# Attention probabilities turned by VectorE blocks and a trip through DRAM instead of by TensorE

## What was changed

The probabilities are laid out in blocks of 32 columns with the heads inside a block. VectorE turns each 32x32 block in place; four transfers for each chunk of up to two tiles write the blocks to a DRAM buffer (pieces of 512 bytes), and one transfer reads the chunk back, so that keys lie on partitions (pieces of 2 KB). The high half is now made by ScalarE and the low half by GpSimd, both from SBUF. Normalising moves from GpSimd to ScalarE. Scores and exponentials are made two slots ahead instead of one; the four heads' scores get a bank each, and the output product a bank of its own. Orders, fills and the places of weight splits change with it.

```diff
-SPLIT_AT = {(0, 0): [0, 1], (0, 3): [2], (1, 0): [3, 4, 5]}
-FILLS = [(2, 0, 2), (2, 0, 2), (2, 1, 2, 3), (3, 0, 1, 1, 3)]
+SPLIT_AT = {(0, 1): [0, 1], (0, 2): [2, 3], (0, 3): [4, 5]}
+FILLS = [(0, 2, 2), (2, 4, 2), (2, 4, 2), (0, 2, 2)]
+BLOCK = 32
+NB = P // BLOCK
...
-        s_bank = [PS[0], PS[1], PS[2], PS[0]]
-        pt_bank = [PS[3], PS[4]]
+        s_bank = PS[0:R]
+        o_bank = PS[4]
         ctx_bank = PS[5]
         A_, B_ = PS[6], PS[7]
+        turned = [nc.dram_tensor(f"turned{k}", ((3 + k) * NB, BLOCK, NB * P), F32) for k in range(2)]
...
+                def move_out(g, b, i, c):
+                    p, at = i % 2, slice(2 * c * NB, min(2 * c + 2, i + 1) * NB)
+                    sp.wait_ge(s_turned, pts(g, b, i) + min(2 * c + 2, i + 1))
+                    for a in range(NB):
+                        src = prob[p][a * BLOCK:(a + 1) * BLOCK, at, :, :].rearrange("k c h q -> k c (h q)")
+                        dst = turned[p][at, :, a * P:(a + 1) * P].rearrange("c k f -> k c f")
+                        sp.dma_start(dst, src).then_inc(s_out[c], 16)
+
+                def move_in(g, b, i, c):
+                    p, tiles = i % 2, slice(2 * c, min(2 * c + 2, i + 1))
+                    sp.wait_ge(s_out[c], 16 * NB * moved(g, b, i, c) + 16 * NB)
+                    src = turned[p][tiles.start * NB:tiles.stop * NB, :, :].rearrange("(j c) k f -> (c k) j f", c=NB)
+                    sp.dma_start(ptraw[p][:, tiles, :], src).then_inc(s_raw[c], 16)
+
+                def move(g, b, i, first=False):
+                    chunks = range(i // 2 + 1)
+                    for c in chunks:
+                        move_out(g, b, i, c)
+                    if not first:
+                        sp.wait_ge(s_acc, slot(g, b, i))
+                        sp.nop(nofuse=True)
+                    for c in chunks:
+                        if not first:
+                            sp.wait_ge(s_raw[c], 16 * moved(g, b, i, c) + c)
+                            sp.nop(nofuse=True)
+                        move_in(g, b, i, c)
...
# SyncE: at each slot, move(*following(g, b, i)); the group's weight loads stand between them
# TensorE, one slot
-                    score(0)
-                    turn(g, b, i, 0)
-                    score(1)
-                    if i >= 1:
-                        turn(g, b, i, 1)
...
+                    nxt = following(*following(g, b, i))
...
+                    score(0)
+                    score(1)
+                    fill(FILLS[i][0])
                     score(2)
+                    score(3)
+                    fill(FILLS[i][1])
+                    values(g, b, i, range(0, i + 1))
+                    fill(FILLS[i][2])
+                    output(g, b, i, rows)
# ScalarE
+                def normalise(g, b, i, h):
+                    if h % 2 == 0:
+                        act.wait_ge(s_rinv, slot(g, b, i) * 2 + (h // 2 + 1))
+                    p = prob[i % 2][:, 0:(i + 1) * NB, h, :]
+                    nc.scalar.activation(p, p, ACT.Copy, scale=rinv[:, i % 2, h:h + 1]).then_inc(s_prob, 1)
...
-                    nc.scalar.activation(pthi[:, j, :], pt_bank[j % 2][:, :], ACT.Copy).then_inc(s_pthi, 1)
+                    nc.scalar.activation(pthi[:, j, :], ptraw[i % 2][:, j, :], ACT.Copy).then_inc(s_pthi, 1)
...
+                    for j in range(i + 1):
+                        pt_high(g, b, i, j)
...
+                    if exists(nxt, last):
+                        for h in range(R):
+                            exponent(*nxt, h)
+                        for h in range(R):
+                            normalise(*nxt, h)
+                    next_weights()
...
+                    ctx_high()
# GpSimd
-                def normalise(g, b, i, h):
...
-                    nc.gpsimd.tensor_tensor(p, p, rinv[:, i % 2, h:h + 1].to_broadcast([P, (i + 1) * P]),
-                                            ALU.mult).then_inc(s_prob, 1)
+                def pt_low(g, b, i, j):
+                    pool.wait_ge(s_pthi, pts(g, b, i) + (j + 1))
+                    nc.gpsimd.tensor_tensor(ptlo[:, j, :], ptraw[i % 2][:, j, :], pthi[:, j, :].bitcast(F32),
+                                            ALU.subtract).then_inc(s_ptlo, 1)
# VectorE
-                def pt_low(g, b, i, j):
-                    dve.wait_ge(s_pthi, pts(g, b, i) + (j + 1))
-                    nc.vector.tensor_tensor(ptlo[:, j, :], pt_bank[j % 2][:, :], pthi[:, j, :].bitcast(F32),
-                                            ALU.subtract).then_inc(s_ptlo, 1)
+                def turn(g, b, i, j):
+                    if j == 0:
+                        dve.wait_ge(s_prob, slot(g, b, i) * R + R)
+                    p = rows_of(prob[i % 2])[:, j * R * P:(j + 1) * R * P]
+                    nc.vector.transpose(p, p).then_inc(s_turned, 1)
...
+                    if exists(nxt, last):
+                        for j in range(nxt[2] + 1):
+                            turn(*nxt, j)
...
+                    if exists(far, last):
+                        for h in range(R):
+                            maximum(*far, h)
+                        invert(*far, 0)
```

More of the change, by code:

```diff
@@ L227, in pts, with moved @@
                 return g * (2 * TRI[NT]) + (b * TRI[NT] + TRI[i])
+            def moved(g, b, i, c):
+                if c == 0:
+                    return slot(g, b, i)
+                return g * (SLOTS // 2) + (b * (NT // 2) + i - 2)
             def following(g, b, i):
@@ L238, in ahead, with exists @@
             def ahead(g, b, i, last):
[L241 to L244, removed]
+                if last and (b == 1 or i >= 2):
+                    return []
+                if i >= 2:
+                    return [(g + 1, b, k) for k in ((K_, QS[0]) if i == 2 else (V_,))]
                 gn, bn = (g, 1) if b == 0 else (g + 1, 0)
-                return {0: ([(gn, bn, V_, B_)], A_),
-                        1: ([(gn, bn, QS[1], B_)], A_),
-                        2: ([(gn, bn, QS[2], B_), (gn, bn, QS[3], A_)], B_)}[i]
+                return [(gn, bn, k) for k in ((QS[1],) if i == 0 else (QS[2], QS[3]))]
             def late(g, b, i, last):
-                if i == 0 and not (last and b == 1):
-                    return ((g, 1) if b == 0 else (g + 1, 0)) + (QS[0],)
-                if i == 3 and not (last and b == 1):
+                if i == 2 and not (last and b == 1):
                     return ((g, 1) if b == 0 else (g + 1, 0)) + (QS[3],)
-                return None
+                if i == 3 and not last:
+                    return (g + 1, b, QS[0])
+                return None
+            def exists(n, last):
+                return not last or n[0] < G
             def last_group(g):
@@ L326, in _ @@
                 with sp.Fori(0, G - 1) as g:
-                    loads(g)
+                    for b in range(B):
+                        for i in range(NT):
+                            if (b, i) == (0, 0):
+                                load_qkv(g)
+                            move(*following(g, b, i))
+                            if (b, i) == (0, 1):
+                                load_o(g)
                 sp.wait_ge(s_bo, 16 * B * NT)
@@ L354, in _ @@
-                for m in (6, 7):
-                    sp.wait_ge(t_xT, m - 5)
-                    x_load(m)
+                for b in range(B):
+                    for i in range(NT):
+                        if (b, i) == (0, 0):
+                            sp.wait_ge(s_wlo, G * ITEMS)
+                            sp.dma_start(baser[:, :, :], baseT.rearrange("(t p) n -> p t n", p=P)).then_inc(t_base, 16)
+                            sp.dma_start(gw[:, :, :], gateT.rearrange("(t p) n -> p t n", p=P)).then_inc(t_gw, 16)
+                            sp.dma_start(io8[:, :], iota8.broadcast_to([P, E])).then_inc(t_gw, 16)
+                        nxt = following(G - 1, b, i)
+                        if exists(nxt, True):
+                            move(*nxt)
+                        if (b, i) == (0, 1):
+                            sp.wait_ge(s_wolo, G * (R - 1))
+                            sp.wait_ge(s_wolo_pool, G)
+                            x_load(0)
+                            x_load(1)
+                            sp.dma_start(lar, loraAT.rearrange("(t p) n -> p t n", p=P)).then_inc(t_la, 16)
+                            sp.dma_start(lbr, loraB).then_inc(t_lb, 16)
+                        if (b, i) == (0, 3):
+                            sp.wait_ge(t_baselo, KT)
+                            x_load(2)
+                            sp.dma_start(bb, base_b.broadcast_to([P, HID])).then_inc(t_bb, 16)
+                            x_load(3)
+                        if (b, i) == (1, 0):
+                            sp.wait_ge(t_lalo, 1)
+                            x_load(4)
+                            sp.wait_ge(t_lblo, 1)
+                            x_load(5)
+                        if (b, i) == (1, 1):
+                            sp.wait_ge(t_xT, 1)
```

(97 more changed lines are left out.)

244 lines of the change are left out of this document (99 added, 145 removed).

## The program it belongs to

```python
mod = (_silu(L0_c) @ L0_wmod).reshape(L0_c.shape[0], 6, 1, -1)
h = _layernorm(x, axis=-1) * (1 + ca) + sa
# attention
q, k, v = h @ Wq + bq, h @ Wk + bk, h @ Wv + bv        # 32, 8 and 8 heads of 128
q, k = _rope(q, pos), _rope(k, pos)
scores = jnp.einsum('bgrsd,bgtd->bgrst', qg, k) / jnp.sqrt(jnp.float32(D))
scores = jnp.where(causal[None, None, None], scores, jnp.finfo(scores.dtype).min)
probs = jax.nn.softmax(scores, axis=-1)
ctx = jnp.einsum('bgrst,bgtd->bgrsd', probs, v)
x = x + ga * (ctx @ Wo + bo)
# linear layer with experts
h = _layernorm(x, axis=-1) * (1 + cb) + sb
x = x + gb * (h @ base_w.T + base_b + 2 * routed_lora(h))   # top 2 of 8 experts, rank 16
```

## Where the time went without the edit

| | before |
|---|---|
| time, median of 3 | 898.8 us (897.2 to 900.83) |
| profiled execution, its own time | 896.66 us |
| its span | 894.8 us |
| TensorE matmul busy | 853.8 us (95%) |
| VectorE busy | 624.9 us (70%) |
| ScalarE busy | 413.5 us (46%) |
| GpSimd busy | 516.6 us (58%) |
| DMA traffic | 38.68 MB, 15511 packets |
| granted TensorE clock, mean | 0.988 of full speed |

### Its profile

How to read it: one execution, slowest core, us unless ns; L and a number is a source line. 1 busy time by engine, 2 the same in 40 slices (tenths; PEclk the granted TensorE clock), 3 DMA queues, 4 the chain that set the end, 5 groups by cost and what they waited for, 6 DMA issues and landing times.

```text
span 894.8 us, 14603 instructions
## 1 busy us (share of the span) xinstructions
PE 853.8 (95%) x4352; PEld 694.8 (78%) x4352; DVE 624.9 (70%) x1484; ACT 413.5 (46%) x1018; POOL 516.6 (58%) x521
## 2 busy tenths in 40 slices
PE   4889999999999999999999999999999999979987
PEld 2667888788878888788878887888878787868776
DVE  4756767776767767776777677767777677677676
ACT  3426444545454453635454545454453545544431
POOL 1556565665665665666565666565566555664563
PEclk9989999999999999999999999999999999979999
DMA  9731010100101020102010100002010101020001
GB/s 329 252 117 47 2 71 1 47 0 11 60 3 44 0 70 0 47 0 70 0 47 0 36 34 25 22 0 70 0 47 0 48 0 48 1 70 25 13 21 51
DMA packets 15511, 38.68 MB, mean 43 GB/s; under 512 B 2560, under 2 KB 3200, under 8 KB 13440
## 3 DMA queue, kind: packets, MB, share of 16 engines
q1 hardware_dynamic: 15488, 38.39, 12.4%
HBM read 36.29 MB, written 2.10 MB: 43 GB/s over the span
## 4 chain that ended last, share of the span: by engine, by line
PE 71%; DVE 11%; ACT 7%; issue 5%; POOL 4%; DMA 1%; SPq 0%; ACTq 0%; DVEq 0%; POOLq 0%
PE bank L370 21%; PE bank L372 20%; PE bank L371 20%; PE bank L415 7%; POOL ropeA L943 3%; ACT prob L721 2%; ACT pthi L727 1%; POOL qklo L948 1%; DVE bank L1121 1%; DVE wolo L1315 1%; DVE ropeB L1107 1%; ACT ctxhi L842 1%; DVE ropeB L1105 1%; ACT wohi L854 1%; DMA rawo<-in_wmod 1%
## 5 line engine op out<-in xcount | busy, mean ns | idle before, releaser
L955 POOL TENSOR_TENSOR prob<-prob,rinv 128x128 f32<-128x128 f32 (+3 forms) x256 | 188.7, 758 | 166.2 <-DVE rinv L1127 165.9
L370 PE MATMUL bank<-hThi,wqkvhi 128*128 128x512 f32 (+1 forms) x448 | 178.9, 399 | 5.4 <-DVE hTlo L1261 2.9
L721 ACT ACTIVATE prob<-bank,negmax 128x128 f32<-128x128 f32 (+3 forms) x256 | 134.5, 526 | 87.1 <-DVE negmax L1121 86.4
L372 PE MATMUL bank<-hThi,wqkvlo 128*128 128x512 f32 (+1 forms) x448 | 173.4, 387 | 0.0
L371 PE MATMUL bank<-hTlo,wqkvhi 128*128 128x512 f32 (+1 forms) x448 | 173.3, 387 | 0.0
L1132 DVE TENSOR_TENSOR ptlo<-bank,pthi 128x512 fp32r<-128x512 f32 x160 | 109.6, 686 | 68.3 <-ACT pthi L727 68.3
L943 POOL TENSOR_TENSOR ropeA<-ropeA,ropeB 128x512 f32<-128x512 f32 x80 | 102.9, 1286 | 93.0 <-DVE ropeB L1107 92.0
L707 ACT ACTIVATE qkhi<-ropeA 128x512 fp32r<-128x512 f32 x80 | 50.5, 632 | 211.9 <-POOL ropeA L943 211.9
L1121 DVE CUSTOM_DVE_ANT_0 bank<-bank,const 128x128 f32<-128x128 f32 (+3 forms) x256 | 125.4, 496 | 21.9 <-PE bank L372 20.3
L948 POOL TENSOR_TENSOR qklo<-ropeA,qkhi 128x512 fp32r<-128x512 f32 x80 | 103.3, 1291 | 59.0 <-ACT qkhi L707 59.0
L370 PE MATMUL bank<-wohi,ctxhi 128*128 128x512 f32 x256 | 106.9, 418 | 3.4 <-DVE ctxlo L1308 1.2
(11 more groups left out here) (149 smaller groups left out, 1444.5 us busy)
## 6 DMA issues: line engine op xcount, KB each, us to landing
rawq<-in_Wq SPq DMA_DIRECT2D x8, 1024.0 KB, 6.6
rawo<-in_Wo SPq DMA_DIRECT2D x8, 1024.0 KB, 4.8
rawo<-in_wmod SPq DMA_DIRECT2D x2, 1024.0 KB, 10.5
wmx<-in_wmod SPq DMA_DIRECT2D x2, 1024.0 KB, 10.3
rawk<-in_Wk SPq DMA_DIRECT2D x8, 256.0 KB, 2.6
rawv<-in_Wv SPq DMA_DIRECT2D x8, 256.0 KB, 2.9
prob<-in_wmod SPq DMA_DIRECT2D x2, 1024.0 KB, 10.5
acc<-in_bo SPq DMA_DIRECT2D x8, 256.0 KB, 8.9
```

Of the source, the lines that this page charges most:

```text
L370: nc.tensor.matmul(out, whi, xhi, start=start, stop=False)
L372: return nc.tensor.matmul(out, wlo, xhi, start=False, stop=stop)
L721: nc.scalar.activation(prob[i % 2][:, h, 0:(i + 1) * P], s_bank[h][:, 0:(i + 1) * P], ACT.Exp, bias=negmax[:, i % 2, h:h + 1], scale=-1.0, ...
L955: nc.gpsimd.tensor_tensor(p, p, rinv[:, i % 2, h:h + 1].to_broadcast([P, (i + 1) * P]), ALU.mult).then_inc(s_prob, 1)
```

## Timing with the edit

Run time went up by 7.8%.

The changed kernel takes 968.0 us (median of 4 runs, 966.13 to 973.84) against 899.06 us, a ratio of 1.0784 with a 95% interval of 1.0755 to 1.0812: 7.8% slower. The forecast was 850 us.

What follows compares the result with a forecast made beforehand. The prediction took TensorE to bound the kernel, busy 99.45 us of 100 in the attention stretch. Transposes removed, waits (12 us) and longer start (5 us) gave 898.8 - 66 + 17 = 850 us, range 820 to 890 us.

Steps and rivals of the forecast that it cites:

- None becomes the bound by its sum: VectorE, ScalarE and GpSimd, with the exchanged work, all stay under the 88% or so that an 11 us slot would allow.
- 12 us for all waits: Added for latency waits: turned tiles' trip through DRAM, and the context's high half queued on ScalarE; 12 us.
- The queue that the prediction named: On ScalarE, the context's high half stands behind four exps and four scalings, just before TensorE wants it.
- GpSimd's low halves: GpSimd gives up 188.7 us of normalising and takes 160 low parts at about 1.29 us, 206 us.
- Transposes off TensorE: 640 transposes of the probabilities leave TensorE; their 97.8 us busy time overlaps neighbours', so 66 us is taken off.
- The longer start: At the kernel's start, 5 us added.
- Latency of the transfers: Turned tiles have one slot, about 11 us, to reach DRAM and return; a four-tile slot needs about 10 us, nearly fitting.
- the strongest way to the other side: 512-byte transfers don't overlap, a four-tile slot needs about 21 us, time near 950 to 1040 us; slower given 0.16.
- the trip: Two overlapping chunks, each out to DRAM and back, need about 10 us in a four-tile slot.
- the prediction had 11: A slot of the attention loop was taken as about 11 us, the time turned tiles have for DRAM and back.

Runs made afterwards that it cites:

- both swaps undone: The changed kernel with the low half made on VectorE and the normalising on GpSimd again, as before the change; 996.9 us, ratio 1.1088.

## Afterwards

### Why the prediction was wrong

The forecast was 850 us (820 to 890), and 968.0 us were measured. The main cause of the loss is that two pieces of the exchanged work stand, in queues that are worked off in order, in front of operations that TensorE waits for: ScalarE's scalings ahead of the context's high half (the context is the product of the probabilities with V), and GpSimd's low halves of 1.29 us each between the high halves and that product. With the scalings left out the kernel took 901.4 us, and with the low halves cut to 32 of 512 columns as well 856.4 us. These two pieces together are 111.6 us, more than the 69 us by which the change is slower; the turns, the transfers and the deeper pipeline were all still there. This shows what the two pieces cost where they stand. It doesn't show that they cost less in another place: three other placements were slower, as said below.

**"None becomes the bound by its sum", and so 12 us for all waits: the step that failed.** The prediction compared each engine's sum of busy times with the time of the slots, found room on all, and added 12 us for waits behind the exponentials and scalings. The sums came as forecast: VectorE, ScalarE and GpSimd are busy 605.5, 521.4 and 527.1 us of 966.3, and none is full. The 12 us didn't: TensorE's three main waits went from 3.7 to 118.4 us, and its idle time from 41.0 to 145.5 us. The queue that the prediction named, with the context's high half behind four exponentials and four scalings, is the right place, but the waits for the context's low half alone are 59.0 us. Each slot is a chain over all the engines: the turns and maxima on VectorE, exponentials and scalings on ScalarE, the context's high and low halves, the product with Wo. An operation for a slot two ahead then delays one that TensorE needs now, and a sum of busy times can't show that. In one slot of the changed kernel (the first of a group's second batch) the context was ready at 445.84 us, ScalarE took it up at 449.05, behind 2.13 us of scalings, and TensorE stood for 2.96 us. Without the scalings it stood 0.95 us in the same kind of slot.

**GpSimd's low halves were priced by their busy time only.** The prediction had 206 us for them (202.3 measured) and took them to fit by that sum. On VectorE a low half took 686 ns, as long as three matmuls of the product with V, which step by 0.23 us each; on GpSimd it takes 1293 ns, and TensorE stops before each tile. In one slot with four tiles of the changed kernel:

```profile
482.39 0.50 PE L443 MATMUL bank<-pthi,vhi 128*128 128x512 f32 x1 [1.38 <-POOL ptlo L1001]
...
483.63 0.50 PE L443 MATMUL bank<-pthi,vhi 128*128 128x512 f32 x1 [0.28 <-POOL ptlo L1001]
...
484.88 0.50 PE L443 MATMUL bank<-pthi,vhi 128*128 128x512 f32 x1 [0.28 <-POOL ptlo L1001]
...
486.12 0.50 PE L443 MATMUL bank<-pthi,vhi 128*128 128x512 f32 x1 [0.28 <-POOL ptlo L1001]
```

The tiles step by 1.24 us, GpSimd's pace, where three matmuls need 0.69. The waits for these low halves are 37.7 us in total, and those for the low halves of q and k, made by the same queue, 21.7 us.

**Transposes off TensorE, taken as 66 us: right, a little low.** The changed kernel's matmuls are all in the run with both pieces gone, and there the granted clock is that of before (0.989 and 0.988). TensorE is busy 780.4 us in it against 853.8 before, 73.4 us less.

**The longer start, taken as 5 us: about right.** The first sum into the accumulator starts at 82.5 us, and at 75.5 us before, 7.0 us later; 2.2 us of that are already a wait for the context's low half.

**Latency of the transfers as what may spoil it, and as the strongest way to the other side: wrong mechanism.** That case named 950 to 1040 us, and the time lies in it, but by luck: not by its cause. With the transfers and their waits left out the kernel took 971.2 us, no faster. In the trace of the changed kernel ScalarE's high halves never stood for a transfer. The main forecast had the trip right at about 10 us in a four-tile slot. After, 128 KB out landed in 2.5 us and 512 KB back in 3.8 us (issues by the page), and in one such slot the writes were issued from 467.63 us on and the reads by 474.42 (472.32 + 2.10):

```profile
turned<-prob SPq DMA_DIRECT2D x256, 128.0 KB, 2.5
ptraw<-turned SPq DMA_DIRECT2D x64, 512.0 KB, 3.8
...
467.63 4.29 SPq L313 DMA_DIRECT2D turned<-prob  x8
472.32 2.10 SPq L320 DMA_DIRECT2D ptraw<-turned  x2
```

With 3.8 us for the last to land that is 10.6 us, an estimate. Eight slots take 105.8 us in the loop of the changed kernel, 13.2 us each (the prediction had 11), and this hides the trip.

The Trainium skill, DMA: Bandwidth & Descriptors, section Anatomy of one DMA — SWDGE (gpsimd) path, gives a transfer on GpSimd's path a fixed cost of about 2 us, mostly the write receipt. These transfers are on SyncE's queue, which is another path; their 2.5 us for 128 KB is of that size, and no run here separates the receipt from the rest.

**The account of the 71.5 us between the two profiled spans (894.8 and 966.3).** The transposes gone: -73.4 us of busy time. TensorE idle: 41.0 before, 145.5 after, +104.5 us. The other 40.4 us are busy time that the same matmuls take more than in the run with both pieces gone (820.8 against 780.4), and the prediction had no term for it. Most of it goes with the clock. In the first slot of a group's first batch TensorE stands 3.21 us for the context's low half, and when it goes on its granted clock is 0.50, the lower of its two levels (1.2 GHz in place of 2.4). The matmuls there, and the stretch with its granted clock (columns as in the row of 100 us of the loop: PE, PEld, DVE, ACT and POOL busy, clock, DMA share, GB/s):

```profile
496.84 0.39 PE L445 MATMUL bank<-hThi,wqkvlo 128*128 128x512 f32 x1
500.44 0.79 PE L443 MATMUL bank<-wohi,ctxhi 128*128 128x512 f32 x1 [3.21 <-DVE ctxlo L1354]
501.03 0.63 PE L444 MATMUL bank<-wolo,ctxhi 128*128 128x512 f32 x1
...
506.46 0.39 PE L445 MATMUL bank<-qkhi,qklo 128*128 128x512 f32 x1
...
500.00:506.00 6.00, 5.56 (x13) 4.42 (x14) 2.84 (x6) 1.67 (x3) 2.36 (x2) 0.50 0.21 77
```

The matmuls step by 0.43 us there and by 0.23 us elsewhere. Added up over stretches of 1 us, TensorE was busy at the lower level for 62.5 us in the changed kernel, 17.3 us before and 12.6 us with both pieces gone. Half of the difference of 49.9 us, so about 25 of the 40.4 us, is then the clock's, an estimate. Behind a wait the next matmul also follows after 0.34 us and not 0.23; the three waits number 105 in the changed kernel and 49 with both pieces gone, which makes another 6 us. The remaining 9 us aren't placed. So each wait costs more here than the time it lasts.

**What stays open.** The three waits are not independent: cutting GpSimd's low halves alone gave 19 us, and with the scalings gone 45 us; leaving the turns out alone gave 10 us, and wasn't run together with anything. Moving the work didn't help: with the low halves on VectorE, ahead of the maxima, the kernel took 1070.2 us, with the normalising on GpSimd in addition 996.9 us, and with the context's high half ahead of the scalings 991.5 us. No kernel had the low halves on VectorE behind the maxima, or the shallower pipeline of before with the new layout. Whether some order of the queues brings the full work under the time of before wasn't found.

### What to carry to other kernels

When the bound engine is 99% busy, work taken off it is worth its price only if what takes its place fits into the gaps of the dependency chain, and not just into the free share of an engine: here all three engines stayed under 64% busy, and the kernel was 69 us slower. For each operation that moves, ask which operation the bound engine waits for stands behind it in the same queue, and how long: here four scalings of about 0.55 us ahead of one context copy, in 62 of 64 slots, of which 26 made TensorE wait. A wait seen in the trace isn't worth its length either way: removed alone it may come back elsewhere (cutting the low halves short took 24.6 us off their wait and put 12.9 us on the context's), and removed with its neighbour it may bring back the clock too (0.963 in the change, 0.989 with both pieces gone).

### What the runs showed that was not expected

- Over 80 MB of traffic through DRAM, with the DMA engines busy 46 to 50% of the time in the loop against 7 to 10% before, cost nothing measurable: 968.0 us with it and 971.2 us without.
- The mean granted clock fell with TensorE's idle time, though not one to one: 0.989 with 74.4 us idle (854.8 - 780.4, scalings gone and low halves short), 0.963 with 145.5 us (the change), 0.906 with 203.6 us (1070.3 - 866.7, low halves on VectorE), but 0.957 with 173.2 us (990.6 - 817.4, both swaps undone). Where the waits lie counts too: with the low halves short TensorE was idle for less time than in the change (135.9 against 145.5 us), but the clock was lower (0.947).
- Moving 160 low halves from GpSimd, busy 55%, to VectorE, busy 63%, gave VectorE 119 us of busy time and made the kernel 102 us slower (968.0 to 1070.2). They all stood ahead of the maxima. Of the two profiled spans' difference of 104.0 us (1070.3 - 966.3), 58.1 us are idle time of TensorE and 45.9 us busy time; it was busy at the lower clock level for 179.9 us, against 62.5 us in the change.
